# Twelve-head stacks, four early score banks, low weight parts on GpSimd and new task positions in an attention and expert layer

## The edit

`RING` goes from 8 to 12 heads, and images follow each other in the ring without a gap. `max_out` holds four score tiles, not two. Up to the first expert product the `mx` family uses four PSUM banks (two of them those of gate and up, idle until then) in place of two. The low parts of the two largest weight pieces (2048 columns each) are taken by GpSimd and no longer by VectorE, and TensorE waits for low parts where it first needs them. The small late weights and the second half of `Wd` are loaded at tasks of their own. The filler is given by task: 8 and 111 in all, 52 of them before the first `mx`. All tables of positions are new; the first shared-expert product of image 0 moves from -4.08 to -11.11, ahead of most routing steps, and in the list fewer `st` tasks of image 1 stand ahead of it (12, not 20).

```diff
-RING = 8
+RING = 12
-SPLIT_BY_DVE = 3
+SPLIT_BY_DVE = 1
+IN_PROBS = 3
...
-FILL = dict(mx=1, st=1, tk=1)
-FILL_BEFORE, FILL_START = 8, 62
+FILL_BEFORE = 8
+FILLS = {("q", 0, 0): 6, ("mx", 0, 0): 46, ("mx", 0, 4): 1, ("mx", 0, 5): 1, ("mx", 0, 6): 1, ("mx", 0, 7): 1,
...
+    ("st", 1, 9): 1, ("mx", 1, 35): 1, ("router", 0, 0): 3, ("g", 0, 0): 2}
...
-        max_out = sb("max_out", [P, 2, S], BF16)
+        max_out = sb("max_out", [P, 4, S], BF16)
...
+        early = sum(t[0] in BANK_SM for t in ALL.tasks[:ALL.tasks.index(("g", 0, SHARED))])
+        early_bank = (sm_bank[0], sm_bank[1], pg, pu)
+        def sm_banks(seg, task):
+            return 4 if seg.nth(BANK_SM, task) <= early else 2
         def sm_of(seg, task):
-            return sm_bank[seg.nth(BANK_SM, task) % 2]
+            many = sm_banks(seg, task)
+            return early_bank[seg.nth(BANK_SM, task) % many]
...
+        def ring_of(n, j):
+            return (n * STACK_PAIRS + j) % RING_PAIRS
+        def head_of(n, h):
+            return (n * NH + h) % RING
...
-                    if kind == "rs" and (n, i) == (0, 1):
+                    if kind == "wsm" and i == 0:
                         for dst, src in small:
                             sp.dma_start(dst[:, :], src).then_inc(w_in, 16)
+                    if kind == "wsm" and i == 1:
+                        sp.dma_start(wd_sb[:, :], Wd[:, PAIRS // 2 * D:]).then_inc(wdown_in, 16)
...
+                        if n == 0 and i < 2:
+                            sp.wait_ge(lo_done, CHUNKS - SPLIT_BY_DVE)
...
+            low_ready = {("g", 0, 1): 2, ("g", 0, half_units): 4, ("u", 0, half_units): 6, ("d", 0, 1): CHUNKS - 1}
             def tasks(seg):
-                before = None
                 for kind, n, i in seg.tasks:
-                    fill(head.get(before, 0))
-                    before = task = (kind, n, i)
+                    task = (kind, n, i)
+                    fill(FILLS.get(task, 0))
...
                     if kind in BANK_SM:
-                        bank_free(pe, seg, sm_free, BANK_SM, task, banks=2)
+                        bank_free(pe, seg, sm_free, BANK_SM, task, banks=sm_banks(seg, task))
...
+                    if (kind, n, i) in low_ready:
+                        pe.wait_ge(lo_done, low_ready[kind, n, i] + 1 - SPLIT_BY_DVE)
...
+                        if (n, i) == (0, 0):
+                            pe.wait_ge(sm_free, early)
```

## The computation

```python
q, k, v = (split_heads(x @ w.T) for w in (wq, wk, wv))
attn = softmax(where(causal, q @ k.T * 8 ** -0.5, -inf))
x = layernorm(x + merge_heads(attn @ v) @ wo.T)
scores = sigmoid(x @ router.T)                 # 64 experts, 8 groups
coef = top8(scores + bias, best 4 groups) weights, summing to 2.5
moe = sum_e (silu(x @ Wg[e]) * (x @ Wu[e]) * coef[:, e]) @ Wd[e]
shared = (silu(x @ SWg) * (x @ SWu)) @ SWd
out = layernorm(x + moe + shared)
```

## Baseline

| | |
|---|---|
| time, median of 3 runs | 956.91 us (956.84 to 958.35) |
| span of the profiled execution | 952.6 us |
| TensorE (PE) busy | 932.2 us, 98% |
| VectorE (DVE) busy | 750.5 us, 79% |
| GpSimd (POOL) busy | 598.4 us, 63% |
| ScalarE (ACT) busy | 462.6 us, 49% |
| mean granted TensorE clock | 0.992 |

### Profiler output for the unedited kernel

One profiled execution on the slowest core, in us unless ns is written; L12 is line 12 of the kernel. 1 busy time (PEld: TensorE's weight loads), 2 busy tenths in 40 slices (PEclk: granted clock), 3 DMA queues, 4 the chain that ended last, 5 costly groups with the idle time before them and its releaser, 6 DMA issues.

```text
span 952.6 us, 16050 instructions
## 1 busy us (share of the span) xinstructions
PE 932.2 (98%) x5008; PEld 581.8 (61%) x5008; DVE 750.5 (79%) x2374; ACT 462.6 (49%) x866; POOL 598.4 (63%) x651
## 2 busy tenths in 40 slices
PE   8899999999999999999999999999999999999996
PEld 3355566666666666666666666675666666666664
DVE  5776887799877997799967997699967996578664
ACT  3355455455555545555555545555545555533221
POOL 2342247775777657775767757776667767775653
PEclk9799999999999999999999999999999999999998
DMA  8552154334534253433534254242633323242431
GB/s 292 159 167 67 50 176 146 113 104 136 181 96 135 92 184 126 136 114 96 192 115 136 84 179 138 94 136 73 211 117 113 114 88 95 87 162 82 138 129 56
DMA packets 64340, 121.70 MB, mean 128 GB/s; under 512 B 6656, under 2 KB 36224, under 8 KB 63744
## 3 DMA queue, kind: packets, MB, share of 16 engines
q1 hardware_dynamic: 64256, 120.67, 39.6%
HBM read 98.37 MB, written 22.02 MB: 126 GB/s over the span
## 4 chain that ended last, share of the span: by engine, by line
PE 85%; DVE 9%; issue 2%; DMA 2%; ACT 1%; SPq 0%; POOL 0%; POOLq 0%; DVEq 0%; ACTq 0%
PE acc L879 12%; PE ob L820 7%; PE sm L790 7%; PE st L808 7%; PE pu L749 6%; PE pg L749 5%; PE pg L751 5%; PE pg L750 5%; PE pu L750 5%; PE pu L751 5%; PE acc L745 4%; PE acc L864 2%; PE acc L866 2%; PE acc L865 2%; PE ob L832 2%
## 5 line engine op out<-in xcount | busy, mean ns | idle before, releaser
L993 POOL TENSOR_TENSOR hid<-hid,coef_b 128x512 f32<-128x512 f32 x240 | 309.5, 1290 | 134.7 <-DVE hid L1250 106.0
L1182 DVE CUSTOM_DVE_ANT_0 max_out<-sm,causal_sb 128x128 bf16<-128x128 f32 (+3 forms) x512 | 236.1, 486 | 60.6 <-PE sm L790 58.6
L942 ACT ACTIVATE hid<-pg 128x512 f32<-128x512 f32 x243 | 145.3, 598 | 245.2 <-PE pg L751 236.6
L914 ACT ACTIVATE probs<-st 128x512 f32<-128x512 f32 (+1 forms) x384 | 192.5, 525 | 75.8 <-PE st L808 74.1
L1241 DVE SCALAR_TENSOR_TENSOR hid<-hid,pg 128x512 f32<-128x512 f32 x243 | 165.8, 682 | 51.1 <-ACT hid L942 50.8
L997 POOL TENSOR_TENSOR hid_lo<-hid,hid_hi 128x512 fp32r<-128x512 f32 x112 | 144.0, 1285 | 75.7 <-ACT hid_hi L949 75.3
L1250 DVE TENSOR_TENSOR hid<-hid,pu 128x512 f32<-128x512 f32 x235 | 160.3, 682 | 30.0 <-PE pu L751 27.8
L979 POOL TENSOR_SCALAR_AFFINE_SELECT probs<-probs 128x256 f32<-128x256 f32 x256 | 97.8, 408 | 75.3 <-ACT probs L914 75.3
L790 PE MATMUL sm<-k_stack,q_stack 72*128 72x128 bf16 (+3 forms) x512 | 132.8, 307 | 3.7 <-DMA k_stack<-k_rows_dram 1.9
L749 PE MATMUL pg<-x_hi,wg_hi 128*128 128x512 f32 x240 | 127.7, 532 | 0.3 <-DVE hid L1241 0.2
L808 PE MATMUL st<-q_stack,k_stack 96*128 96x512 bf16 (+3 forms) x512 | 125.9, 304 | 0.2
(11 more groups left out here) (161 smaller groups left out, 1295.4 us busy)
## 6 DMA issues: line engine op xcount, KB each, us to landing
coef_b<-coef_dram SPq DMA_DIRECT2D x128, 512.0 KB, 3.9
q_rows_dram<-qk_parts SPq DMA_DIRECT2D x24, 384.0 KB, 4.1
k_rows_dram<-qk_parts SPq DMA_DIRECT2D x24, 384.0 KB, 3.5
q_stack<-q_rows_dram SPq DMA_DIRECT2D x64, 144.0 KB
k_stack<-k_rows_dram SPq DMA_DIRECT2D x64, 144.0 KB
xT_sb<-in_xT SPq DMA_DIRECT2D x8, 256.0 KB, 3.8
y<-in_x SPq DMA_DIRECT2D x8, 256.0 KB, 3.9
out<-out_sb SPq DMA_DIRECT2D x8, 256.0 KB, 2.6
```

The lines of the kernel that those rows point to most:

```text
L914: act.activation(probs[:, h % HG, at:at + wide], st_bank[i % 2][:, 0:wide], ACT.Exp, scale=C ** -0.5).then_inc(exp_done, 1)
L942: act.activation(hid_of(n, i), gate_bank(n, i)[:, :], ACT.Tanh, scale=0.5).then_inc(tanh_done, 1)
L993: pool.tensor_tensor(hid_of(n, i), hid_of(n, i), coef_b[:, half % 2, j, :], ALU.mult)\
L1182: last = dve.tensor_tensor_reduce(out=max_out[:, seg.nth(BANK_SM, task) % 2, col:col + wide], in0=sm_of(seg, task)[:, col:col + wide], in1 ...
```

## Forecast, written ahead of the run

The prediction took TensorE to set the time almost everywhere, with only the head able to move. Its terms summed as 956.9 - 18 (filler) - 3 (stack loads) + 1 (waits for low parts) = 937 us, range 924 to 952 us.

## Measured

The edit saved 1.5% of the run time.

| | before | after |
|---|---|---|
| time, median of 4 runs | 957.63 us | 942.01 us (941.38 to 942.93) |
| ratio, 95% interval | | 0.9847 (0.9827 to 0.9866) |
| span of the profiled execution | 952.6 us | 940.4 us |
| TensorE busy | 932.2 us | 912.0 us |
| VectorE busy | 750.5 us | 772.0 us |

The change makes the kernel 15.6 us faster. The two profiled spans differ by 12.2 us: the profiled execution of before was a short one for its kernel (spans of its later executions ran from 951.6 to 958.4 us), so the profiles show less of the gain than the medians do.

The account below looks back on a forecast made before the run.

Parts of the forecast that it names:

- TensorE's filler in the head is where the time lies, and the steady stretch gives nothing: First 120 us: filler delays ready products, other engines have room; steady stretch, TensorE busy 100 of 100 us, gains next to nothing.
- 121 filler matmuls fewer are 41 us, of which half is won (18 us): Head: about 41 us of filler go; part becomes waiting for VectorE, about half is won, 18 us.
- the guessed factor: Head: the assumption that about half of the 41 us of removed filler is won, 18 us.
- The 0.34 us apiece: Head: the price of one filler matmul, from 240 in flight for 81.0 us.
- the first stacks come 3 us sooner: Head: fewer large weights load ahead of the first stacks, so the 7.67 us load of the keys shortens; 3 us gained.
- the 4.72 us taken for undisturbed: Head: a store of 4.72 us, taken as the undisturbed transfer that the 7.67 us load of the keys should come nearer to.
- four banks let TensorE run ahead: Head: four banks let TensorE run ahead of the maxima, making the 18 us filler gain possible; no size of its own.
- waits for low parts on GpSimd cost 1 us: Start of the experts: TensorE waits less regularly, now for low parts from GpSimd; 1 us lost.
- the clock may fall in the head when filler goes: Head: with half the filler gone TensorE's clock falls, GpSimd's low parts come late; some 10 us more, 967 us; slower 0.11.

## Looking back

### Why the prediction was right in sum and wrong in parts

The main cause of the measured 15.6 us: before the first expert products TensorE worked through 240 filler matmuls in line with real ones, and the change takes out half of them where the new order and four banks leave it something better to do. With the old rule of filler put back into the new kernel the time was 956.92 us, that of the kernel before. The other half of the cause is that the new order (task positions and the places of the filler) and the banks are needed for it: half the filler taken from the old kernel gave 955.57 us, two banks in the new one 966.1 us, and less filler with four banks on the old positions 958.12 us. Without any one of the three, as tried here, the gain is gone, so the parts cannot be added up.

- **That TensorE's filler in the head is where the time lies, and the steady stretch gives nothing.** Right. The first image ends 14.2 us earlier in the profile and the last 12.1 us, so the images behind the first give back 2.1 us.
- **That 121 filler matmuls fewer are 41 us, of which half is won (18 us).** The price was too high and the guessed factor, here a little under a half, made up for it; that 937 us came near 942.01 is partly luck. The 0.34 us apiece were time in flight divided by the count. What one costs the line is its spacing: in the trace of after 46 in a row take 10.09 us, 0.22 us each, so 121 are 26.5 us. Putting back 96 cost 14.9 us, 0.16 us each; some of them fall into waits, as TensorE's waits in the first 120 us are 13.1 us without and 9.7 us with them. On TensorE: Matmul & The Clock Gate, section "Back-to-back issue gap", the Trainium skill gives columns divided by 2.4 GHz plus 2.5 ns for a single gap at the full clock, 216 ns for 512 columns; by that rule 121 are an estimated 26 us, and the trace agrees with 219 ns. The same section gives 131 ns for a stream of loads and matmuls of 512 columns; here the measurement decides, and it is 219 ns.
- **That the first stacks come 3 us sooner, since fewer weights load ahead of them.** This step failed: the loads became shorter and the start became later by more. The first score product came at 23.8 us, and before at 22.8. From the issue of the first stack load to that product it took 3.7 us (20.14 to 23.79) in place of 6.2 (16.64 to 22.79), and the store of the keys took 3.54 us in place of 4.72; the 4.72 us taken for undisturbed was measured at a DMA share of 1.01. But that store began at 16.51 us in place of 11.83: GpSimd's first large low part made VectorE's last subtraction of the keys take 4.38 us in place of 0.69, and that subtraction itself began 1.1 us later. With the low parts on VectorE the first score product came at 21.4 us, 1.4 us sooner than before. A later load of the keys still took 11.95 us from issue to use.
- **That four banks let TensorE run ahead, which makes the rest possible.** Right, and needed: with two banks the new kernel took 966.1 us, 24 us more, with 25 waits of TensorE for the maxima (11.0 us).
- **That waits for low parts on GpSimd cost 1 us.** The trace of after shows no wait of TensorE for GpSimd. Moving the low parts to it brought about 3.7 us in sum, in spite of the stall: with them back on VectorE the kernel took 945.68 us, though the intervals of the two ratios overlap.
- **That the clock may fall in the head when filler goes.** Named only as the way to a slower kernel. In the change the clock falls where TensorE waits for the first stacks (0.66 from 20 to 30 us), but the mean is 0.993. It falls to 0.977 with less filler and four banks on the old positions, and to 0.977, at 947.82 us, when the 59 filler matmuls behind the first score product are left out of the change. How much of the time is the clock's is not settled: with filler put into the waits of the old positions it came back to 0.996 and the time only from 958.12 to 953.74 us, but that filler cost time too: its 79 matmuls are an estimated 17 us at 0.22 us each, and TensorE's waits fell by 11.6 us only.

The prediction gave the new positions in the head no term. With their filler they were a condition of the gain. What in them does it is argued from the trace and not isolated: VectorE, the next engine to fill, is busy for 96.07 of the first 120 us in place of 84.14. Part of that is expert work that now falls into this stretch; in the first 90 us, ahead of all expert products, it is 68.0 in place of 59.6 us, 3.7 us of it the stalled subtraction.

### What to carry to other kernels

Price a filler matmul by its spacing in a row, not by its time in flight, and ask of each whether it stands in a wait or ahead of a ready product: inside a wait it held the clock here (0.977 to 0.996), in line it costs its spacing (0.22 us). Too little of it costs as well: without the 59 behind the first score product the new kernel was 5.8 us slower. When the fullest engine's load is idle work, taking it out pays only as far as order and buffers let the engine run on; here leaving out any one of the three gave no gain or a loss. So test such parts by taking each out of the finished change as well as by adding each to the old kernel.

### What the runs showed of the hardware

- A subtraction of VectorE with both inputs in SBUF took 4.38 us in place of 0.69 while a GpSimd subtraction ran, and ended 0.55 us after it. The maxima, with one input in PSUM, ran beside the second such GpSimd operation (32.55 to 37.06 us) at their usual 0.29 to 0.69 us. The other way round, in the trace of before, a GpSimd subtraction that started at 22.57 us, while VectorE took a low part (21.57 to 23.86 us), needed 3.50 us, and its like 2.34. On SBUF — State Buffer, section "SBUF: two separate sides", the Trainium skill says that a GpSimd operation that reads SBUF and a VectorE operation with two SBUF inputs take a shared port pair in turn, each for a whole instruction. The trace agrees: the subtraction that started at 11.70 us, behind GpSimd's start at 11.01, ended only after GpSimd's end at 15.53, at 16.08 us.
- What a lost clock costs in time is not one figure here. Filler inside the waits of the old positions cut the clock loss (span times one less the mean granted clock) from 22.0 to 5.7 us by the medians and the time by 4.4 us. An estimated 6 us of that filler stood in line (17 us of filler, 11.6 us less waiting), which leaves about 6 us of clock that gave no time. Yet among the ten executions of the kernel without that filler, clock and time went together: 953.99 us at 0.981 and 961.52 us at 0.975, which is 5.9 us of clock loss and 7.5 us of time.
